# Multiplying the first in-projection block and the first MLP block one token tile at a time

## The chip, the cores and the metric

The kernel runs on all eight NeuronCores of one Trainium2 chip. Cores 0 to 3 share one die, cores 4 to 7 the other. Each core computes its part alone, and nothing is exchanged. The time is device microseconds of the slowest core.

## The reference

A small model of two layers works on x of shape 4 x 256 x 512 in fp32. Four stages each add a normalised result to the stream:

```python
x = x + _layernorm(_L0_attn_ref(_layernorm(x), W_in, conv_w, ...))   # selective state space block
x = x + _layernorm(_L0_ffn_ref(_layernorm(x), gate_w, gate_s, ...))  # gated MLP, integer weights
x = x + _layernorm(_L1_attn_ref(_layernorm(x), Wq, Wkr, ...))        # attention, 32 heads
x = x + _layernorm(_L1_ffn_ref(_layernorm(x), w1, mean_w1, ...))     # gated MLP
```

The change touches the first product of the first two stages. In the state space block it is `proj = hidden_states @ W_in.T` (512 channels to 2 x 1024), whose first half goes through a causal convolution over four tokens and SiLU, and then through `W_x` (1024 to 64). In the first MLP it is `silu((x @ gate_w.T) * gate_s) * ((x @ up_w.T) * up_s)` with 1376 rows in each weight.

## The kernel before

Two cores share one of the four sequences. Both compute the state space block and the first MLP for all 256 tokens; from attention's queries on each computes its own 128. The tokens lie in two tiles of 128. A tile holds every other run of 32 tokens, so in sequence order the tokens are 4 groups of (tile 0: 32, tile 1: 32).

**Products in two halves.** TensorE multiplies a rounded fp32 type (`fp32r`). To keep fp32 accuracy, each operand is split in a high part (rounded by ScalarE) and a low part (the rest, by VectorE or GpSimd), and a product is the sum of three: high x high, low x high, high x low (`split_product`, lines 351 to 356). In the products that change, the stationary operand is a 128x128 piece of the weights and the moving one the tokens, `xh` and `xl`, 128 channels by 256 tokens. Each product loads its stationary operand anew (rows of the engine PEld).

**Tokens.** After a layer norm, TensorE turns each tile (`turn_tokens`, line 318, four transposes), ScalarE writes its high part to `xh` and signals `t_hi` (`tokens_high`, line 331), and VectorE writes its low part to `xl` and signals `t_lo` (`tokens_low`, line 335).

**In-projection.** Sixteen blocks of 128 output channels (`in_block`, line 399): each is 4 pieces of the 512 channels times 3, that is 12 products of 256 columns. Block 0 first waits for both tiles' low parts (line 408). Block f needs its own weights split: ScalarE does the high parts (`in_high`, line 242), in its own queue between the convolution's activations: blocks 0 to 3 first, then four blocks' weights after the activations of blocks 0 and 1, four after those of blocks 2 and 3, and the last four of the convolved half after those of blocks 4 and 5 (lines 1695 to 1713). The low parts of blocks 0 to 3 are VectorE's, the later ones GpSimd's. TensorE runs blocks 0 to 7, half of the `W_x` product (line 481), block 8, and the other half, which needs all eight convolved blocks (`steps_pe`, line 477).

**First MLP.** `mlp0_pe` (line 1039) waits once for both tiles' low parts, then runs 11 blocks of gate and up, each 2 x 4 x 3 = 24 products of 256 columns, and then the down products of 512 columns. ScalarE's queue in that stage also rounds weights and takes absolute values and signs of differences that GpSimd makes of the last MLP's weights (lines 1148 to 1156), as they arrive by DMA through two buffers.

**Warm products.** `keep_warm` (line 358) multiplies a tile of ones in plain fp32, 128 x 128 by 128 columns, n times; each shows as two records. They fill TensorE's waits. Eleven stand ahead of the first transposes, five between those and the in-projection (line 1667), and six ahead of the first MLP (line 1674).

Of the kernel before, what the change touches and what calls it, by code (L numbers as in the profile page):

```python
# [24 lines left out]
BATCH, SEQ, DM = 4, 256, 512  # L25
HALVES = CORES // BATCH
OWN = SEQ // HALVES
TT = SEQ // P
KM = DM // P
# [42 lines left out]
def at_least(eng, sem, value):  # L72

    if value > 0:
        eng.wait_ge(sem, value)
# [65 lines left out]
def program(nc, D, out):  # L141
# [13 lines left out]
    x = keep("x", [P, TT, DM])  # L155
# [3 lines left out]
    xh, xl = keep("xh", [P, KM, SEQ], F32R), keep("xl", [P, KM, SEQ], F32R)  # L159
# [9 lines left out]
    bank = lambda b: ps[:, b, :]  # L169
# [66 lines left out]
    def in_part(w, f):  # L236
        return w(chunks[f // PIECES][0])[:, f % PIECES * DM:(f % PIECES + 1) * DM]
# [44 lines left out]
    def weight_ready(pe, name):  # L282
        i = index[name]
        pe.wait_ge(*hi_at(i))
        pe.wait_ge(*lo_at[i])
# [4 lines left out]
    x_added, turned, t_hi, t_lo = sem("x_added"), sem("tokens_turned"), sem("tokens_hi"), sem("tokens_lo")  # L290
# [27 lines left out]
    def turn_tokens(pe, u, n, tile, b):  # L318

        pe.wait_ge(ln_normed, normed_before(u) + 1)  # L320
        for c in range(KM):
            mm = nc.tensor.transpose(bank(b)[:, c * P:(c + 1) * P], xn[:, tile, c * P:(c + 1) * P], ident)
        mm.then_inc(turned, 1)
# [5 lines left out]
    as_seq = lambda ap: ap.rearrange("p (b t i) -> p b t i", t=TT, i=RUN)  # L329
# [21 lines left out]
    def split_product(out, wide, tall, first, last, flip=False):  # L351

        (th, tl), (mh, ml) = tall, wide
        nc.tensor.matmul(out, th, mh, start=first, stop=False)  # L354
        nc.tensor.matmul(out, th, ml, start=False, stop=False)  # L355
        return nc.tensor.matmul(out, tl, mh, start=False, stop=last)  # L356

    def keep_warm(pe, n, b):

        for _ in range(n):  # L360
            nc.tensor.matmul(bank(b)[:, 0:P], ones[:, :], ones[:, :], start=True, stop=True)  # L361
# [30 lines left out]
    in_prod, gate_prod, conv_begun, tap, conv_done, gate_done, gate_silu = (  # L392
        sem("in_products"), sem("gate_products"), sem("conv_begun"), sem("conv_tap"), sem("conv_done"), sem("gate_done"), sem("gate_silu"))
# [5 lines left out]
    def in_block(pe, f):  # L399

        part, b = divmod(f, KI)
        pe.wait_ge(in_hi, f + 1)
        if f < PIECES:
            pe.wait_ge(first_lo, f + 1)
        else:
            pe.wait_ge(in_lo, f + 1 - PIECES)
        if f == 0:
            pe.wait_ge(t_lo, TT)
        if part == 1:
            if b < 3:  # L410
                pe.wait_ge(conv_done, GATE_BANKS[b] + 1)
            elif b == 4:
                pe.wait_ge(bm_made, 1)
            elif b < 6:
                pe.wait_ge(gate_done, {3: 3, 5: 4}[b])
        dst = bank(b if part == 0 else GATE_BANKS[b])[:, 0:SEQ]
        hi, lo = (in_part(w, f).rearrange("p (k o) -> p k o", k=KM) for w in (hi_of, lo_of))
        for k in range(KM):
            mm = split_product(dst, (xh[:, k, :], xl[:, k, :]), (hi[:, k, :], lo[:, k, :]), k == 0, k == KM - 1)
        mm.then_inc((in_prod, gate_prod)[part], 1)  # L420
# [56 lines left out]
    def steps_pe(pe):  # L477
# [10 lines left out]
        for f in range(KI):  # L488
            in_block(pe, f)
# [477 lines left out]
    def out_proj_pe(pe):  # L967
        out_product(pe, 0, 5)
        out_product(pe, 1, 5)
        turn_back(pe, TILES - 1)  # L970
        for k in (6, 7):
            for t in range(TT):
                out_product(pe, t, k)
# [63 lines left out]
    X_BANKS = (5, 6)  # L1037

    def mlp0_pe(pe):
        pe.wait_ge(t_lo, 2 * TT)  # L1040
        for f in range(F0):
            name = f"gu{f // 2}"
            if f % 2 == 0:
                weight_ready(pe, name)
            at_least(pe, h_done, f - 3)
            n = min(2, F0 - f // 2 * 2)
            hi, lo = (w(name).rearrange("p (f a k o) -> p f a k o", f=n, a=2, k=KM) for w in (hi_of, lo_of))
            for a in range(2):
                for k in range(KM):
                    mm = split_product(bank(f % 4)[:, a * SEQ:(a + 1) * SEQ], (xh[:, k, :], xl[:, k, :]),  # L1050
                                       (hi[:, f % 2, a, k, :], lo[:, f % 2, a, k, :]), k == 0, k == KM - 1)
            mm.then_inc(gu_prod, 1)

        for t, lo, hi in ((0, 0, 4), (1, 0, 4), (0, 4, F0), (1, 4, F0)):
            tile = slice(t * P, (t + 1) * P)
            for f in range(lo, hi):
                name = f"down{f // 4}"
                if t == 0:
                    if f % 4 == 0:
                        weight_ready(pe, name)  # L1060
                    pe.wait_ge(h_hi, f + 1)
                    pe.wait_ge(h_lo, f + 1)
                whi, wlo = (w(name)[:, (f % 4) * DM:(f % 4 + 1) * DM] for w in (hi_of, lo_of))
                mm = split_product(bank(MLP0_BANKS[t]), (whi, wlo), (hh[:, f, tile], hl[:, f, tile]), f == 0, f == F0 - 1)
                if f == F0 - 1:
                    mm.then_inc(y_prod, 1)
                elif t == TT - 1 and f % 4 == 3:
                    mm.then_inc(rows_used, 1)
# [254 lines left out]
    def att_pe(pe):  # L1323
# [73 lines left out]
        for g in range(GROUPS):  # L1397
# [13 lines left out]
            if g > 0:  # L1411
                output(g - 1, range(HPG - 1, HPG))
            attend(g)
        keep_warm(pe, 6, Q_BANK)
        output(GROUPS - 1, range(HPG))

# [117 lines left out]

    def mlp1_pe(pe):
        keep_warm(pe, 24, 2)
        pe.wait_ge(ln_normed, normed_before(X_MLP1) + 1)
        for c in range(KM):
# [80 lines left out]
    with nc.Block() as block:  # L1619
# [40 lines left out]
        @block.tensor  # L1660
        def _(pe):
            pe.wait_ge(consts_made, 2)
            keep_warm(pe, 11, 0)
            pe.wait_ge(ident0_in, 16)
            for t in range(TT):
                turn_tokens(pe, X0 + t, t, t, (6, 7)[t])
            keep_warm(pe, 5, 0)
            steps_pe(pe)
            scan_pe(pe)
            out_proj_pe(pe)  # L1670
            keep_warm(pe, 20, 0)
            turn_tokens(pe, x_unit(END_SSM, 0), TT, 0, X_BANKS[0])
            turn_tokens(pe, x_unit(END_SSM, 1), TT + 1, 1, X_BANKS[1])
            keep_warm(pe, 6, 0)
            mlp0_pe(pe)
            keep_warm(pe, 9, 0)
            turn_tokens(pe, x_unit(END_MLP0, 0), 2 * TT, 0, X_BANKS[0])
            keep_warm(pe, 24, 0)
            turn_tokens(pe, x_unit(END_MLP0, 1), 2 * TT + 1, 1, X_BANKS[1])
            keep_warm(pe, 5, 0)  # L1680
            att_pe(pe)
            mlp1_pe(pe)
# [191 lines left out]
```

## Time and profile before

| | us |
|---|---|
| median of 3 runs | 400.31 (400.07 to 400.9) |
| the profiled execution's own time | 399.29 |
| span of its slowest core, core 3 | 397.3 |
| spans of the others | 390.5 to 395.1 |

The span goes from the first to the last instruction of a core; the time has a little around it. Times in rows are microseconds from the start of the span. Engines are PE (TensorE's products), PEld (its weight loads), ACT (ScalarE), DVE (VectorE), POOL (GpSimd) and SP (SyncE, which issues DMAs). A row of a timeline joins equal instructions that follow each other; the bracket is the idle time ahead of them and what ended it. Products are pipelined, so one is shown for longer than it holds up the next: the pace is read from the starts. PEclk is the granted clock of TensorE as a share of 2.4 GHz; ahead of the first record of a clock it shows 1.00 whatever the clock was, and there the pace of the products tells it.

### The profile page before, as it was taken

What the parts mean: (1) busy time and instruction counts of PE and PEld (TensorE: products, weight loads), DVE (VectorE), ACT (ScalarE), POOL (GpSimd) and SP (SyncE); (2) the same over time, 40 slices, a digit from 0 to 9 for tenths busy, and PEclk for the clock granted to TensorE, in tenths of its full rate; (3) what the DMA queues carried; (4) which work ended last, traced back from release to release, by engine and by line L of the source; (5) the groups of instructions that cost most, each with busy time, mean ns of one, the idle gap of its engine ahead of it and who ended that gap; (6) DMA issues with size and microseconds to landing.
All of it is one profiled execution on the core that took longest, in us unless ns stands there. A gap on an engine that the chain in (4) does not pass through costs nothing.

```text
span 397.3 us, 6147 instructions; the slowest of 8 cores (390.5 to 397.3 us)
## 1 busy us (share of the span) xinstructions
PE 357.2 (90%) x2283; PEld 314.8 (79%) x2283; DVE 299.8 (75%) x421; ACT 249.9 (63%) x473; POOL 230.0 (58%) x163
## 2 busy tenths in 40 slices
PE   7999798988899998999799999987999849999992
PEld 6968698888898887998589888766888648888840
DVE  4755899999999868668787886768689664758732
ACT  3785879977677346469643699896999755201100
POOL 1498579999998316444546436279599598000000
PEclk9899989999999999999999999998999969999998
DMA  7971950200100646999983896797889963218400
GB/s 203 327 248 45 287 202 0 107 1 2 55 0 2 211 113 206 282 325 326 308 266 164 270 318 258 247 310 289 317 308 271 322 266 119 94 48 287 143 0 26
DMA packets 14845, 75.22 MB, mean 189 GB/s; under 512 B 1616, under 2 KB 2016, under 8 KB 9184
## 3 DMA queue, kind: packets, MB, share of 16 engines
q1 hardware_dynamic: 14672, 74.77, 57.0%
q8 instruction: 18, 0.29, 0.3%
q14 instruction: 11, 0.09, 0.1%
q10 hardware_dynamic: 144, 0.07, 0.1%
HBM read 74.56 MB, written 0.28 MB: 188 GB/s over the span
## 4 chain that ended last, share of the span: by engine, by line
PE 37%; issue 19%; POOL 14%; DVE 10%; ACT 8%; DMA 8%; SPq 1%; POOLq 0%; DVEq 0%; ACTq 0%
PE psum L354 8%; PE psum L356 8%; PE psum L355 8%; POOL ssm_scratch L680 7%; DMA keep_raw<-in_w_in 4%; DMA beside_pair<-in_mlp_pair 4%; PE psum L361 3%; ACT keep_wh L261 3%; POOL beside_pair L1148 2%; PE psum L860 2%; PE psum L1347 2%; POOL ssm_scratch L668 2%; DVE work_probs L1488 2%; PE psum L1338 1%; PE psum L1359 1%
## 5 line engine op out<-in xcount | busy, mean ns | idle before, releaser
L1148 POOL TENSOR_TENSOR beside_pair<-beside_pair 128x512 f32<-128x512 f32 x42 | 69.0, 1667 | 52.2 <-DMA beside_pair<-in_mlp_pair 50.8
L680 POOL TENSOR_TENSOR ssm_scratch<-ssm_scratch,ssm_cm 128x1024 f32<-128x1024 f32 x23 | 54.7, 2387 | 9.3 <-DVE ssm_scratch L800 9.3
L261 ACT ACTIVATE keep_wh<-keep_raw 128x2048 fp32r<-128x2048 f32 (+3 forms) x31 | 57.8, 1871 | 1.5 <-PE psum L356 1.2
L271 DVE TENSOR_TENSOR keep_wl<-keep_raw,keep_wh 128x2048 fp32r<-128x2048 f32 (+3 forms) x21 | 50.6, 2415 | 7.7 <-ACT keep_wh L261 7.6
L307 POOL TENSOR_TENSOR keep_ln_small<-keep_ln_small,keep_minus_half 128x1 f32<-128x1 f32 x13 | 7.6, 586 | 81.4 <-DVE keep_ln_small L303 81.4
L271 POOL TENSOR_TENSOR keep_wl<-keep_raw,keep_wh 128x512 fp32r<-128x512 f32 x32 | 46.4, 1481 | 8.5 <-ACT keep_wh L261 8.4
L354 PE MATMUL psum<-keep_xh,keep_wh 128*128 128x256 f32 x168 | 48.6, 289 | 0.4 <-DVE keep_xl L337 0.3
L355 PE MATMUL psum<-keep_xl,keep_wh 128*128 128x256 f32 x168 | 47.7, 284 | 0.0
L356 PE MATMUL psum<-keep_xh,keep_wl 128*128 128x256 f32 x168 | 47.6, 283 | 0.0
L860 PE MATMUL psum<-keep_const,ssm_scratch 128*128 128x128 f32 x272 | 36.5, 274 | 5.9 <-POOL ssm_scratch L680 5.7
L354 PE MATMUL psum<-over_split_diag_h,over_normed_u_turned_h 128*128 128x256 f32 x112 | 35.4, 316 | 3.1 <-DVE over_normed_u_turned_l L818 2.4
L860 PEld LDWEIGHTS psum<-keep_const,ssm_scratch 128*128 128x128 f32 x272 | 30.4, 141 | 7.8 <-POOL ssm_scratch L680 6.8
L1155 ACT ACTIVATE beside_pair<-beside_pair 128x1024 f32<-128x1024 f32 x21 | 22.2, 1058 | 22.6 <-POOL beside_pair L1148 22.6
L361 PE MATMUL psum<-keep_ones 128*128 128x128 f32 x252 | 33.2, 293 | 1.0 <-POOL keep_ones L1726 1.0
L723 ACT ACTIVATE ssm_scratch<-ssm_dt,keep_vec 128x255 f32<-128x255 f32 x64 | 28.4, 501 | 8.8 <-DVE ssm_scratch L800 7.3
L361 PEld LDWEIGHTS psum<-keep_ones 128*128 128x128 f32 x252 | 32.4, 208 | 1.4 <-POOL keep_ones L1726 1.0
L354 PEld LDWEIGHTS psum<-keep_xh,keep_wh 128*128 128x128 f32 x168 | 32.1, 191 | 1.6 <-DVE keep_xl L337 0.7
L356 PE MATMUL psum<-over_split_diag_h,over_normed_u_turned_l 128*128 128x256 f32 x112 | 32.4, 289 | 0.0
L355 PE MATMUL psum<-over_raw_diag_l,over_normed_u_turned_h 128*128 128x256 f32 x112 | 32.0, 286 | 0.0
L355 PEld LDWEIGHTS psum<-keep_xl,keep_wh 128*128 128x128 f32 x168 | 31.8, 190 | 0.0
L356 PEld LDWEIGHTS psum<-keep_xh,keep_wl 128*128 128x128 f32 x168 | 31.8, 190 | 0.0
L1549 PE MATMUL psum<-keep_raw,last_own_turned 128*128 128x256 f32 x112 | 25.2, 380 | 0.8 <-ACT last_own_turned L1577 0.8
(212 smaller groups left out, 963.9 us busy)
## 6 DMA issues: line engine op xcount, KB each, us to landing
beside_pair<-in_mlp_pair SPq DMA_DIRECT2D x21, 1024.0 KB, 8.0
keep_raw<-in_mlp_pair SPq DMA_DIRECT2D x10, 1024.0 KB, 5.7
keep_raw<-in_w_q SPq DMA_DIRECT2D x8, 1024.0 KB, 10.1
keep_raw<-in_w_o SPq DMA_DIRECT2D x8, 1024.0 KB, 10.3
keep_raw<-in_w_gu SPq DMA_DIRECT2D x5, 1024.0 KB, 9.3
keep_raw<-in_w_kv SPq DMA_DIRECT2D x5, 1024.0 KB, 8.6
keep_raw<-in_w_in SPq DMA_DIRECT2D x3, 1024.0 KB, 13.5
keep_raw<-in_w_out SPq DMA_DIRECT2D x2, 1024.0 KB, 16.4
```

The source lines that it names most:

```text
L261: nc.scalar.activation(hi_of(name), raw_of(name), ACT.Copy).then_inc(w_hi, 1)
L271: ins = eng.tensor_tensor(lo_of(name)[:, part], raw_of(name)[:, part], f32(hi_of(name)[:, part]), ALU.subtract)
L354: nc.tensor.matmul(out, th, mh, start=first, stop=False)
L355: nc.tensor.matmul(out, th, ml, start=False, stop=False)
L356: return nc.tensor.matmul(out, tl, mh, start=False, stop=last)
L361: nc.tensor.matmul(bank(b)[:, 0:P], ones[:, :], ones[:, :], start=True, stop=True)
L680: nc.gpsimd.tensor_tensor(slot[h][s % 2], slot[h][s % 2], weights(4 * h, 4), ALU.mult).then_inc(weighted_pool, 1)
L723: ins = nc.scalar.activation(by_state(dst)[:, n, 1:SEQ], dt[:, s * SEQ + 1:(s + 1) * SEQ], ACT.Exp, scale=vec[:, a:a + 1])
L860: mm = nc.tensor.matmul(ps_y[:, t * P:(t + 1) * P], part[:, t * P:(t + 1) * P], ident, start=start and t == 0, stop=stop and t == TT - 1, ...
L1148: ins = nc.gpsimd.tensor_tensor(dw[i % 2][:, part], dw[i % 2][:, part], dm[i % 2][:, part], ALU.subtract)
L1155: nc.scalar.activation(dm[i % 2], dw[i % 2], ACT.Abs, accum_out=diff_sums[:, a, j:j + 1]).then_inc(d_abs, 1)
L1549: mm = nc.tensor.matmul(bank(M_BANKS[j % 2])[:, a * 256:(a + 1) * 256], own_t[:, k, :], w[:, a, k, :], start=k == 0, stop=k == KM - 1)
```

## The change

Block 0 of the in-projection and block 0 of the MLP's gate and up no longer take the 256 tokens at once. For each token tile, TensorE waits for the tile's high part, multiplies it with the high and the low weights (`tile_high`), then waits for the tile's low part and multiplies it with the high weights (`tile_low`). A product's moving operand and its output are then the tile's 128 columns, four runs of 32. The number of products doubles. The waits for the low parts of both tiles ahead of the block are gone, and of the warm products one is left ahead of the in-projection (of five) and one ahead of the first MLP (of six).

```diff
--- before.py
+++ after.py
@@ -355,6 +355,24 @@
         nc.tensor.matmul(out, th, ml, start=False, stop=False)
         return nc.tensor.matmul(out, tl, mh, start=False, stop=last)
 
+    of_tile = lambda ap, t: as_seq(ap)[:, :, t, :]
+
+    def tile_high(parts, t):
+
+        for dst, hi, lo, opens, _ in parts:
+            for k in range(KM):
+                moving = f32r_tile(xh, k, t)
+                nc.tensor.matmul(of_tile(dst, t), hi[:, k, :], moving, start=opens and t == 0 and k == 0, stop=False)
+                nc.tensor.matmul(of_tile(dst, t), lo[:, k, :], moving, start=False, stop=False)
+
+    def tile_low(parts, t):
+        for dst, hi, lo, _, closes in parts:
+            for k in range(KM):
+                mm = nc.tensor.matmul(of_tile(dst, t), hi[:, k, :], f32r_tile(xl, k, t), start=False, stop=closes and t == TT - 1 and k == KM - 1)
+        return mm
+
+    f32r_tile = lambda x, k, t: of_tile(x[:, k, :], t)
+
     def keep_warm(pe, n, b):
 
         for _ in range(n):
@@ -404,8 +422,6 @@
             pe.wait_ge(first_lo, f + 1)
         else:
             pe.wait_ge(in_lo, f + 1 - PIECES)
-        if f == 0:
-            pe.wait_ge(t_lo, TT)
         if part == 1:
             if b < 3:
                 pe.wait_ge(conv_done, GATE_BANKS[b] + 1)
@@ -415,6 +431,14 @@
                 pe.wait_ge(gate_done, {3: 3, 5: 4}[b])
         dst = bank(b if part == 0 else GATE_BANKS[b])[:, 0:SEQ]
         hi, lo = (in_part(w, f).rearrange("p (k o) -> p k o", k=KM) for w in (hi_of, lo_of))
+        if f == 0:
+            for t in range(TT):
+                pe.wait_ge(t_hi, t + 1)
+                tile_high([(dst, hi, lo, True, True)], t)
+                pe.wait_ge(t_lo, t + 1)
+                mm = tile_low([(dst, hi, lo, True, True)], t)
+            mm.then_inc(in_prod, 1)
+            return
         for k in range(KM):
             mm = split_product(dst, (xh[:, k, :], xl[:, k, :]), (hi[:, k, :], lo[:, k, :]), k == 0, k == KM - 1)
         mm.then_inc((in_prod, gate_prod)[part], 1)
@@ -1037,7 +1061,6 @@
     X_BANKS = (5, 6)
 
     def mlp0_pe(pe):
-        pe.wait_ge(t_lo, 2 * TT)
         for f in range(F0):
             name = f"gu{f // 2}"
             if f % 2 == 0:
@@ -1045,7 +1068,14 @@
             at_least(pe, h_done, f - 3)
             n = min(2, F0 - f // 2 * 2)
             hi, lo = (w(name).rearrange("p (f a k o) -> p f a k o", f=n, a=2, k=KM) for w in (hi_of, lo_of))
-            for a in range(2):
+            if f == 0:
+                both = [(bank(0)[:, a * SEQ:(a + 1) * SEQ], hi[:, 0, a, :, :], lo[:, 0, a, :, :], a == 0, a == 1) for a in range(2)]
+                for t in range(TT):
+                    pe.wait_ge(t_hi, TT + t + 1)
+                    tile_high(both, t)
+                    pe.wait_ge(t_lo, TT + t + 1)
+                    mm = tile_low(both, t)
+            for a in range(2) if f > 0 else ():
                 for k in range(KM):
                     mm = split_product(bank(f % 4)[:, a * SEQ:(a + 1) * SEQ], (xh[:, k, :], xl[:, k, :]),
                                        (hi[:, f % 2, a, k, :], lo[:, f % 2, a, k, :]), k == 0, k == KM - 1)
@@ -1664,14 +1694,14 @@
             pe.wait_ge(ident0_in, 16)
             for t in range(TT):
                 turn_tokens(pe, X0 + t, t, t, (6, 7)[t])
-            keep_warm(pe, 5, 0)
+            keep_warm(pe, 1, 0)
             steps_pe(pe)
             scan_pe(pe)
             out_proj_pe(pe)
             keep_warm(pe, 20, 0)
             turn_tokens(pe, x_unit(END_SSM, 0), TT, 0, X_BANKS[0])
             turn_tokens(pe, x_unit(END_SSM, 1), TT + 1, 1, X_BANKS[1])
-            keep_warm(pe, 6, 0)
+            keep_warm(pe, 1, 0)
             mlp0_pe(pe)
             keep_warm(pe, 9, 0)
             turn_tokens(pe, x_unit(END_MLP0, 0), 2 * TT, 0, X_BANKS[0])
```

## Rows read from the trace of the kernel before

**Rows 1.** List of cores: span, mean granted clock.

```profile
core 1: 394.8 us, clock 0.977
...
core 3: 397.3 us, clock 0.975
```

**Rows 2.** Chain of waits, core 3, first 50 us: start, length, what.

```profile
5.12 17.29 DMA keep_raw<-in_w_in
...
27.72 1.09 PE psum L481 x4
```

**Rows 3.** Timeline of TensorE, core 3: start, length, what [idle before it].

```profile
8.84 2.34 PE L361 MATMUL psum<-keep_ones 128*128 128x128 f32 x10
10.83 0.56 PE L354 MATMUL psum<-keep_xh,keep_wh 128*128 128x256 f32 x1
...
12.92 0.28 PE L354 MATMUL psum<-keep_xh,keep_wh 128*128 128x256 f32 x1
...
14.36 0.28 PE L354 MATMUL psum<-keep_xh,keep_wh 128*128 128x256 f32 x1
...
26.58 2.22 PE L481 MATMUL psum<-ssm_x_conv,early_wx 128*64 128x256 f32 x8
```

**Rows 4.** Timeline of ScalarE, core 3, 12 to 30 us.

```profile
21.60 0.73 ACT L431 ACTIVATE ssm_x_conv<-early_conv 128x256 f32<-128x256 f32 x2
22.43 2.19 ACT L249 ACTIVATE keep_wh<-keep_raw 128x512 fp32r<-128x512 f32 x4
```

**Rows 5.** Windows of core 3: stretch, length, busy (count) by engine, PEclk, DMA.

```profile
8.66:12.07 3.41, 3.41 (x19) 3.41 (x18) 2.75 (x6) 2.27 (x4) 0.00 (x0) 0.50 1.02 311
12.07:15.48 3.41, 3.41 (x30) 3.41 (x30) 1.41 (x4) 1.49 (x3) 0.00 (x0) 1.00 0.97 312
...
49.62:53.03 3.41, 3.41 (x19) 3.41 (x18) 3.20 (x4) 1.85 (x5) 1.71 (x1) 0.50 0.98 334
53.03:56.45 3.42, 3.42 (x31) 3.42 (x31) 3.42 (x4) 2.39 (x8) 2.71 (x3) 1.00 0.60 252
```

**Rows 6.** Chain of waits, core 3, 152 to 180 us.

```profile
156.84 6.15 DMA beside_pair<-in_mlp_pair
```

**Rows 7.** Timeline of TensorE, core 3, 152 to 206 us.

```profile
152.23 1.50 PE L361 MATMUL psum<-keep_ones 128*128 128x128 f32 x12
153.81 0.39 PE L354 MATMUL psum<-keep_xh,keep_wh 128*128 128x256 f32 x1
...
186.76 0.47 PE L354 MATMUL psum<-keep_wh,mlp_hh 128*128 128x512 f32 x1 [0.46 <-issue]
...
197.92 0.47 PE L354 MATMUL psum<-keep_wh,mlp_hh 128*128 128x512 f32 x1 [2.74 <-ACT keep_wh L261]
```

**Rows 8.** Timeline of VectorE, core 3, first 36 us.

```profile
8.74 0.68 DVE L337 TENSOR_TENSOR keep_xl<-psum,keep_xh 128x512 fp32r<-128x512 f32 x1
9.71 0.69 DVE L337 TENSOR_TENSOR keep_xl<-psum,keep_xh 128x512 fp32r<-128x512 f32 x1 [0.29 <-ACT keep_xh L333]
```

**Rows 9.** Timeline of TensorE, core 3, from the start.

```profile
1.03 4.73 PE L361 MATMUL psum<-keep_ones 128*128 128x128 f32 x22 [1.03 <-POOL keep_ones L1726]
```

**Rows 10.** Groups by shape, weight loads, core 3: count, busy us, mean ns, idle before.

```profile
L354 PEld LDWEIGHTS psum<-keep_xh,keep_wh 128*128 128x128 f32 x168 | 32.1, 191 | 1.6 <-DVE keep_xl L337 0.7 <-ACT keep_wh L249 0.4 <-issue 0.2
...
L1347 PEld LDWEIGHTS psum<-att_keys,work_q_turned 128*128 128x128 f32 x64 | 10.0, 194 | 1.5
```

**Rows 11.** Timeline of weight loads, core 3, 275 to 276.3 us.

```profile
275.65 0.53 PEld L1347 LDWEIGHTS psum<-att_keys,work_q_turned 128*128 128x128 f32 x4
276.09 0.10 PEld L1348 LDWEIGHTS psum<-small_mask,small_ident 128*128 128x128 bf16 x1
```

**Rows 12.** Timeline of ScalarE, core 3, 152 to 172 us.

```profile
158.99 0.46 ACT L1075 ACTIVATE mlp_mid<-psum,keep_scales 128x256 f32<-128x256 f32 x1
159.86 0.48 ACT L1075 ACTIVATE mlp_mid<-psum,keep_scales 128x256 f32<-128x256 f32 x1 [0.41 <-PE psum L356]
...
167.65 1.06 ACT L1155 ACTIVATE beside_pair<-beside_pair 128x1024 f32<-128x1024 f32 x1 [4.89 <-POOL beside_pair L1148]
```

## The prediction

> **What bounds the kernel now.** I read the list of cores first: the time is that of the slowest of eight cores, core 3, whose span is 397.3 us beside 394.8 on core 1 [rows 1]. A saving must therefore be one on core 3, and a loss on another core is free up to some 2.5 us.
>
> The chain of waits of core 3 tells what sets the first stage: the last piece of in-projection weights, issued at 5.12 us and landing at 22.41, and behind it ScalarE's rounding, the convolution and the last products of the projection to time step, B and C at 27.72 us [rows 2]. The first block's products are not in it, but they run close beside. From its first product at 10.83 TensorE has no gap up to the first two of those projections (26.58 plus four records of 0.215, so 27.44), and waits 0.28 us there [rows 2, 3]. ScalarE is through with its queue at 22.33 and goes on at 22.43, when the weights are in: 0.10 us to spare [rows 4]. It rounds later weights only after it has taken up earlier blocks, so a later TensorE is felt here after 0.10 us, and an earlier one wins nothing.
>
> The rows of windows show TensorE's clock at 1.2 GHz from 8.66 to 12.07 us and at 2.4 GHz behind it [rows 5]. Products of 256 columns start every 0.213 us at the lower level and every 0.120 at the higher (12 from 12.92 to 14.36) [rows 3].
>
> In the MLP the chain of core 3 runs through a load of the last MLP's weights (156.84 to 163 us), GpSimd's differences and ScalarE [rows 6], not through the block that changes. TensorE streams from 153.81, yet later it waits 0.46 and 2.74 us: 3.2 us to spare [rows 7].
>
> **Fewer warm products.** Four of five go ahead of the in-projection. Each is two records of 0.2 us at 1.2 GHz: ten records delay the first product from 8.84 to 10.83, two would end at 9.27 [rows 3]. The first tile's low part is there at 9.43, the second's at 10.40 [rows 8], the high parts each 0.7 earlier; with a wait for each tile none of them holds TensorE back. So the first product comes 1.56 us sooner. Ahead of the MLP five of six go: two records of 0.112 instead of twelve, so products start near 152.5, not 153.81: 1.3 us sooner [rows 7].
>
> **Twice the products at half the width.** The first in-projection block becomes 24 products of 128 columns instead of 12 of 256, the first MLP block 48 instead of 24. The trace of before has no product of this rounded type with 128 columns. Its bounds are half of a 256-column one, 0.060 us at 2.4 GHz (0.107 at 1.2), and a plain fp32 product of the same shape, the warm one, 2 x 0.112 us (2 x 0.215) [rows 7, 9]. Nearest to it stands a row between them, TensorE's weight loads. Every product loads its own 128x128 weights: 191 ns a load for the rounded type, 194 ns for the score products [rows 10]. Among the score products are narrow ones, and there the loads set the pace: four loads, two of them for products of 64 columns, start from 275.65 to 276.09, one every 0.11 us, where 64 columns need half of that [rows 11]. A load as long gives the same floor. I take the pace of the wide product for the narrow one, 0.120 us and 0.213 us: both blocks double. The order, high before low, changes no count.
>
> The Trainium skill (TensorE: Matmul & The Clock Gate, "LDWEIGHTS (loading the stationary operand)") divides a load's columns by 1.2 GHz, 107 ns here, and the 0.11 us of the row agrees. The same page ("Back-to-back issue gap") has pairs of load and product at 128 columns come every 81 ns, which speaks against the value taken: by it the MLP block would take an estimated 3.9 us and not 5.8.
>
> MLP block: 48 x 0.120 = 5.8 us from 152.5, until 158.3; before, 24 x 0.120 from 153.81, until 156.7. TensorE is 1.6 us later. ScalarE comes to the block's first activation at 158.99 anyway; the second, released by TensorE at 159.86, slips 1.6 us, and then ScalarE waits for GpSimd until 167.65, 4.89 us [rows 12]. Of TensorE's 3.2 us to spare the delay takes half. Cost on core 3: nothing; with its cover gone, 1.6 us. Neither edit issues or moves a DMA, and no queue but TensorE's changes. Behind its new waits stand only the block's own products.
>
> In-projection block: 24 x 0.213 = 5.1 us at 1.2 GHz from 9.27. Block 1 starts at 14.39 instead of 12.92, 1.47 us later, if the clock stays low that long.
>
> **The clock.** I think it does. Before the rises at 12.07 and 53.03 the engine ran warm or full-width products back to back for 3.4 us at 1.2 GHz [rows 3, 5]. Before the first rise it had run warm products from 1.03 on: 22 records at 0.213 and a last drain of 0.4 would be 4.9 us, the row has 4.73, so its last two ran fast and the rise came some 4.3 us in [rows 9]. No row shows a rise out of narrow products alone, and from 9.27 to 14.39 there would be nothing else. Full-width work starts at 14.39; I place the rise 3.4 to 4.3 us behind that. In it 16 to 20 full-width products run at 0.213 instead of 0.120 us, 0.093 more each: 1.5 to 1.9 us. I take the longer, that of the rise out of a cold start.
>
> **The sum on core 3:** block 1 late by 1.47, slow products 1.9, less 0.10 to spare on ScalarE, +3.3 us; MLP nothing. What follows hangs on the first stage one for one. The profiled execution took 399.29 us around its span of 397.3; the median, 400.31, is 1.0 above it, and I add the sum to that: 403.6 us, own range 402.8 to 404.4. A core that loses as much stays behind core 3, whose span is the longest by 2.5 [rows 1].
>
> **Rivals.**
> - *The clock rises at 12.07 as before.* For it: TensorE's instructions stand back to back from 8.84 on. Then 13 narrow products run by 12.04 and 11 more take 1.3 us; block 1 starts at 13.4, 0.5 late, 0.4 past what is to spare: 400.7 us, no change. The Trainium skill (same page, "Why this matters for your kernels") asks only that TensorE be kept continuously busy for the full clock; by it this is what happens. Chance 0.20.
> - *A rise between:* one more low stretch as long as that of 8.66, until 15.5. Five full-width products at 0.093 more: 1.47 + 0.5 - 0.1 = +1.9, 402.2 us. Chance 0.13.
> - *At 128 columns the rounded type runs at plain fp32's pace,* 0.43 and 0.223 us. Block 0: 6.5 products until 12.07 and 17.5 x 0.223 = 3.9 us, block 1 at 16.0, 3.0 past what is to spare. MLP: 48 x 0.223 = 10.7 us, until 163.2, 6.5 late, less 3.2. Sum +6.3, 406.6 us. Against it: the load rows give a floor of half that without such a rule. Chance 0.10.
> - *Faster: a narrow product costs half,* 0.107 and 0.060 us. Block 1 starts at 11.8, 1.1 us early. This decides only where the slowest core is one that waits for no transfer in this stage; on core 3 the landing at 22.41 and the load at 156.84 hold. Between 0 and -1.1 us, 399.2 to 400.3. Against it: the load rows. Chance 0.09.
> - *The MLP's delay gets through as well,* 1.6 us on top of the first rival: 402.3. For it: TensorE streams without a gap for 32 us in that stage. Against: the 3.2 us behind. Chance 0.05.
>
> **Numbers.** A measurement of this kernel tells 0.2% (0.8 us) from no change. The forecast has 0.43, the rivals 0.20, 0.13, 0.10, 0.09 and 0.05. Slower: 0.43 + 0.13 + 0.10 + 0.05 and 0.01 of the first rival, 0.72. Same: the rest of that and 0.02 of the faster case, 0.21. Faster: 0.07. The range, 400.3 to 405.0, leaves out the plain-pace case and the faster one, 0.19.
>
> **What would show it.** In the changed kernel: products of 128 columns in block 0 starting every 0.213 us (0.12 in the MLP), with loads of 190 ns; a granted clock of 0.5 past 12.07 on core 3; block 1 starting near 14.4; ScalarE taking up the weights of 22.43 some 3 us later with no wait for a transfer; the projection of 27.72 near 31; TensorE's wait ahead of 197.9 shrunk. It is wrong if the clock is 1.0 from 12.07 on, if the narrow products come every 0.06 us, or every 0.22.

## The result, and the profile of the changed kernel

The changed kernel takes **401.69 us** (median of 22 runs), the kernel before 400.21 beside it (22 runs): a ratio of 1.0042, with a 95% interval from 1.0026 to 1.0059. It is slower by 1.0 to 2.4 us, 1.7 at the middle. In some executions all cores of a die run slower, whatever the kernel; the ratios and the means over cores leave those out. The forecast had +3.3 and 403.6 us: the sign is right, the size is about twice too large.

The profiled execution took 399.61 us around a span of 397.6, so it is a milder one than the median. The list of cores shows that the slowest core is no longer core 3, but core 4, with core 1 right behind it:

```profile
core 1: 397.4 us, clock 0.980
...
core 3: 397.2 us, clock 0.983
core 4: 397.6 us, clock 0.972
...
core 6: 394.2 us, clock 0.980
```

Core 1 had a span of 394.8 before, core 3 one of 397.3 [rows 1]. Between these two executions the first lost 2.6 us and the second nothing, and on the second the whole forecast had been worked out.

**Core 1 is the forecast's case.** The rows of windows (stretch, length, then busy time and count of PE, PEld, DVE, ACT, POOL, then the granted clock, the DMA share and GB/s) around its first in-projection block:

```profile
6.24:9.65 3.41, 1.46 (x12) 1.26 (x13) 2.90 (x8) 1.37 (x3) 1.34 (x2) 1.00 0.93 239
9.65:13.06 3.41, 3.41 (x19) 3.41 (x17) 2.79 (x5) 2.13 (x4) 0.00 (x0) 0.50 0.98 300
13.06:16.47 3.41, 3.41 (x17) 3.41 (x17) 0.59 (x2) 0.56 (x1) 0.00 (x0) 0.50 0.98 316
16.47:19.90 3.43, 3.43 (x30) 3.43 (x30) 2.04 (x5) 2.87 (x6) 1.70 (x2) 1.00 1.00 329
```

The clock drops to 1.2 GHz (0.50) at 9.65, as the block begins, and stays there for two stretches, where core 3 had only one before [rows 5]. TensorE's timeline of the same core (start, length, instruction):

```profile
9.31 0.39 PE L379 MATMUL psum<-keep_ones 128*128 128x128 f32 x2
9.46 0.30 PE L365 MATMUL psum<-keep_xh,keep_wh 128*128 128x128 f32 x1
...
10.19 0.41 PE L365 MATMUL psum<-keep_xh,keep_wh 128*128 128x128 f32 x1
10.40 0.41 PE L366 MATMUL psum<-keep_xh,keep_wl 128*128 128x128 f32 x1
...
14.45 0.52 PE L354 MATMUL psum<-keep_xh,keep_wh 128*128 128x256 f32 x1
...
16.48 0.29 PE L354 MATMUL psum<-keep_xh,keep_wh 128*128 128x256 f32 x1
16.60 0.28 PE L355 MATMUL psum<-keep_xl,keep_wh 128*128 128x256 f32 x1
```

Products of 128 columns start every 0.213 us at 1.2 GHz (10.19, 10.40), what one of 256 columns takes there [rows 3]. Block 1 starts at 14.45; the forecast had 14.39. The rise follows 2.0 us later, not 3.4 to 4.3.

**Core 6 meets the block at 2.4 GHz.** The same view of the same execution:

```profile
8.52 0.30 PE L365 MATMUL psum<-keep_xh,keep_wh 128*128 128x128 f32 x1
...
8.99 0.28 PE L365 MATMUL psum<-keep_xh,keep_wh 128*128 128x128 f32 x1
9.10 0.28 PE L366 MATMUL psum<-keep_xh,keep_wl 128*128 128x128 f32 x1
...
11.96 0.36 PE L354 MATMUL psum<-keep_xh,keep_wh 128*128 128x256 f32 x1 [0.57 <-DVE keep_wl L253]
```

Here the clock was at 2.4 GHz all along, a narrow product starts every 0.11 us, and the doubled block is over so early that block 1 waits 0.57 us for the low parts of its own weights. Core 3, which met the block at 1.2 GHz before, now does the same: it starts block 1 at 12.58, after 1.41 us of waiting. Up to block 1 the doubled block costs such cores nothing. Core 0 pays behind it: it also runs block 0 at 2.4 GHz and waits, and then its clock is at 1.2 GHz from 13.28 to 16.70, in block 1 and the blocks behind it (windows):

```profile
9.87:13.28 3.41, 1.81 (x16) 1.70 (x16) 1.53 (x3) 2.12 (x4) 0.00 (x0) 1.00 1.00 315
13.28:16.70 3.42, 3.42 (x19) 3.42 (x18) 1.90 (x5) 1.75 (x4) 0.59 (x1) 0.50 0.99 302
```

**Cores 2 and 4 are the first rival's case in kind.** They meet the block at 1.2 GHz, and the clock rises inside it, among narrow products (TensorE of core 2):

```profile
9.28 0.45 PE L365 MATMUL psum<-keep_xh,keep_wh 128*128 128x128 f32 x1
...
9.95 0.41 PE L366 MATMUL psum<-keep_xh,keep_wl 128*128 128x128 f32 x1
10.17 0.37 PE L365 MATMUL psum<-keep_xh,keep_wh 128*128 128x128 f32 x1
10.37 0.27 PE L366 MATMUL psum<-keep_xh,keep_wl 128*128 128x128 f32 x1
10.48 0.28 PE L365 MATMUL psum<-keep_xh,keep_wh 128*128 128x128 f32 x1
...
12.49 0.34 PE L354 MATMUL psum<-keep_xh,keep_wh 128*128 128x256 f32 x1
```

The starts are 0.21 us apart until 10.17 and 0.11 from 10.37 on; block 1 starts at 12.49, two microseconds sooner than on core 1.

**Where the loss goes through.** ScalarE of core 1 (timeline; in brackets the idle time and its releaser):

```profile
14.76 0.56 ACT L450 ACTIVATE early_conv<-psum,keep_vec 128x256 f32<-128x256 f32 x1 [2.48 <-PE psum L371]
17.04 0.57 ACT L450 ACTIVATE early_conv<-psum,keep_vec 128x256 f32<-128x256 f32 x1 [1.71 <-PE psum L356]
...
24.69 2.19 ACT L249 ACTIVATE keep_wh<-keep_raw 128x512 fp32r<-128x512 f32 x4
```

and of core 6:

```profile
21.47 2.18 ACT L249 ACTIVATE keep_wh<-keep_raw 128x512 fp32r<-128x512 f32 x4
```

On core 1 ScalarE waits twice for TensorE and takes up the last weights at 24.69, without a wait for a transfer, 3.2 us after core 6 and 2.3 after 22.43, where core 3 had them before [rows 4]. The first product that closes the stage's normalisation (L522, which waits for the projection) stands 3.2 us apart as well, on core 1 and on core 6:

```profile
31.61 0.58 PE L522 MATMUL psum<-keep_const,early_sq 64*128 64x4 f32 x4 [0.56 <-ACT early_sq L556]
```

```profile
28.39 0.57 PE L522 MATMUL psum<-keep_const,early_sq 64*128 64x4 f32 x4 [0.56 <-ACT early_sq L556]
```

Its start is the measure that I use below for what the first stage loses ("the end of stage one").

**The MLP block** of core 1, as a row of windows: 48 narrow products and two records more in 5.3 us, all at 2.4 GHz.

```profile
154.30:159.60 5.30, 5.30 (x50) 5.30 (x49) 4.93 (x7) 5.13 (x6) 4.52 (x4) 1.00 0.56 234
```

How late it makes what follows is read on one core, before and after. ScalarE of core 3 writes the second tile's high part (L333) in the kernel before (first line) and in the changed one (second); the third line is its second activation in the changed one, which TensorE releases:

```profile
152.43 0.60 ACT L333 ACTIVATE keep_xh<-psum 128x512 fp32r<-128x512 f32 x1 [0.39 <-PE psum L322]
```

```profile
152.84 0.60 ACT L333 ACTIVATE keep_xh<-psum 128x512 fp32r<-128x512 f32 x1 [0.39 <-PE psum L322]
...
161.30 0.47 ACT L1105 ACTIVATE mlp_mid<-psum,keep_scales 128x256 f32<-128x256 f32 x1 [1.45 <-PE psum L356]
```

That activation came at 159.86 before [rows 12], 7.43 us behind the high part, and now comes 8.46 behind it: the block is 1.0 us late. Core 1 gives the same (8.45 for 7.43). The wait that had 2.74 us ahead of 197.92 [rows 7] is 1.38 on core 3 now (first line). Core 1 had 1.37 there before (second line) and has it still (third line):

```profile
197.22 0.47 PE L354 MATMUL psum<-keep_wh,mlp_hh 128*128 128x512 f32 x1 [1.38 <-ACT keep_wh L261]
```

```profile
196.33 0.47 PE L354 MATMUL psum<-keep_wh,mlp_hh 128*128 128x512 f32 x1 [1.37 <-ACT keep_wh L261]
```

```profile
198.45 0.47 PE L354 MATMUL psum<-keep_wh,mlp_hh 128*128 128x512 f32 x1 [1.37 <-ACT keep_wh L261]
```

In all, TensorE's waits among the down products go from 3.20 to 1.58 us on core 3 and from 2.45 to 1.37 on core 1, so on these two the delay is covered.

### The profile page after: what moved, and what is told of

Its sections match the earlier page's. It is cut to its first block, busy times and chain, and to the rows that moved or that the text cites. A ratio compares the mean times of both kernels' runs of the same rounds, so it can differ in the third digit from the quotient of the medians.

```text
span 397.6 us, 6183 instructions; the slowest of 8 cores (392.7 to 397.6 us)
## 1 busy us (share of the span) xinstructions
PE 359.9 (91%) x2301; PEld 318.2 (80%) x2301; DVE 294.0 (74%) x421; ACT 249.5 (63%) x473; POOL 226.2 (57%) x163
## 4 chain that ended last, share of the span: by engine, by line
PE 30%; issue 19%; POOL 15%; DMA 12%; DVE 11%; ACT 9%; SPq 1%; POOLq 0%; DVEq 0%; ACTq 0%
DMA beside_pair<-in_mlp_pair 8%; PE psum L354 7%; POOL ssm_scratch L704 7%; PE psum L356 7%; PE psum L355 6%; DMA keep_raw<-in_w_in 5%; POOL beside_pair L1178 3%; PE psum L379 3%; ACT keep_wh L261 2%; DVE work_probs L1518 2%; PE psum L884 2%; POOL ssm_scratch L692 2%; ACT beside_signs L1186 1%; POOL keep_wl L278 1%; ACT beside_pair L1185 1%
## 5 line engine op out<-in xcount | busy, mean ns | idle before, releaser
L1178 POOL TENSOR_TENSOR beside_pair<-beside_pair 128x512 f32<-128x512 f32 x42 | 65.1, 1573 | 59.2 <-DMA beside_pair<-in_mlp_pair 57.9
L271 DVE TENSOR_TENSOR keep_wl<-keep_raw,keep_wh 128x2048 fp32r<-128x2048 f32 (+3 forms) x21 | 53.1, 2532 | 7.9 <-ACT keep_wh L261 7.8
L354 PE MATMUL psum<-keep_xh,keep_wh 128*128 128x256 f32 x156 | 45.3, 290 | 0.3 <-DVE keep_xl L337 0.3
L355 PE MATMUL psum<-keep_xl,keep_wh 128*128 128x256 f32 x156 | 44.8, 287 | 0.0
L356 PE MATMUL psum<-keep_xh,keep_wl 128*128 128x256 f32 x156 | 44.8, 287 | 0.0
L379 PE MATMUL psum<-keep_ones 128*128 128x128 f32 x234 | 31.7, 297 | 1.0 <-POOL keep_ones L1756 1.0
L379 PEld LDWEIGHTS psum<-keep_ones 128*128 128x128 f32 x234 | 31.0, 212 | 1.5 <-POOL keep_ones L1756 1.0
L354 PEld LDWEIGHTS psum<-keep_xh,keep_wh 128*128 128x128 f32 x156 | 30.4, 195 | 0.9 <-DVE keep_xl L337 0.5
L355 PEld LDWEIGHTS psum<-keep_xl,keep_wh 128*128 128x128 f32 x156 | 30.0, 192 | 0.0
L356 PEld LDWEIGHTS psum<-keep_xh,keep_wl 128*128 128x128 f32 x156 | 30.0, 192 | 0.0
```

The lines of the kernel that those rows point to most:

```text
L271: ins = eng.tensor_tensor(lo_of(name)[:, part], raw_of(name)[:, part], f32(hi_of(name)[:, part]), ALU.subtract)
L1178: ins = nc.gpsimd.tensor_tensor(dw[i % 2][:, part], dw[i % 2][:, part], dm[i % 2][:, part], ALU.subtract)
```

## The experiments

The experiments were measured in three groups (1 to 4; 5 to 8; 9 to 12), each beside its own runs of the kernel before. Letters in the expectations stand for theories: A (and D) puts the loss in the first stage, on cores that meet block 0 at 1.2 GHz; B in the delay of the MLP; C in the missing warm products; E in the doubled block by itself, at any clock.

**1. The in-projection's part alone.** The MLP's block and its six warm products as before.

```diff
 # against the changed kernel, in mlp0_pe and the main list
+        pe.wait_ge(t_lo, 2 * TT)
-            if f == 0:
...
-            for a in range(2) if f > 0 else ():
+            for a in range(2):
...
-            keep_warm(pe, 1, 0)   # ahead of the MLP
+            keep_warm(pe, 6, 0)
```

> Only the in-projection's first block by token tile, with one warm product ahead of it; the MLP and its six warm products as before. Theory A (the first stage carries the loss: its block doubles, and on cores whose clock is low it costs up to 3 us): the mean span of the cores up by 1.0 to 1.3 us, the kernel by 1.0 to 1.7. Theory B (the MLP's later TensorE carries it): the first stage costs under 0.4 us and the kernel is within 0.5 us of before.

Measured: 402.2 us beside 399.68, ratio 1.0065 (1.0035 to 1.0095). All of the loss is there, and 2.5 us are more than the 1.0 to 1.7 that theory A expected of the kernel; the mean core loses 1.2, as expected. In its profile three of eight cores (2, 4 and 5) stay at 1.2 GHz past 12 us, until 16.7, 18.8 and 17.2, and end stage one at 31.8 to 32.4.

**2. The MLP's part alone.** Block 0 of the in-projection and its five warm products as before.

```diff
+        if f == 0:
+            pe.wait_ge(t_lo, TT)
...
-            mm.then_inc(in_prod, 1)
-            return
...
-            keep_warm(pe, 1, 0)   # ahead of the in-projection
+            keep_warm(pe, 5, 0)
```

> Only the MLP's first block by token tile, with one warm product ahead of it; the in-projection as before. Theory A (what TensorE has to spare in the MLP covers 1.3 us): within 0.4 us of before. Theory B (the delay gets through on cores whose TensorE has no gap in the MLP): 0.6 to 1.5 us slower.

Measured: 399.09 us, ratio 0.999 (0.997 to 1.001). No cost of the MLP's doubled block shows: at most 0.4 us by the interval, less than theory B's 0.6 to 1.5, which falls.

**3. Fewer warm products alone.** Both blocks in full width and in the old order.

```diff
 # against the kernel before
-            keep_warm(pe, 5, 0)
+            keep_warm(pe, 1, 0)
...
-            keep_warm(pe, 6, 0)
+            keep_warm(pe, 1, 0)
```

> Before, with one warm product instead of five and of six, both blocks full width. Theory A (width is what costs): no slower than before, 0 to 0.4 us faster, as the first product starts when the second tile's low part is there, 10.4 instead of 10.8 us. Rival theory C (the missing warm products let the clock stay low, and that is the loss): 1 us or more slower, with low clock past 12 us on some cores.

Measured: 400.98 us, ratio 1.0033 (1.0006 to 1.0061). This is slower by 1.3 us with not one narrow product in it, where theory A expected no loss: it is what theory C had expected. Seven of eight cores stay at 1.2 GHz until 14 to 15.9 us, and four also show a stretch of 1.2 GHz of 3.4 us between 153.9 and 159.1, from about the MLP's first block on. Stage one ends at 30.07 in the mean of the eight cores.

**4. High tokens first, in full width,** with one warm product at each place. It has the order of the change without its width.

```diff
 # against the changed kernel, in in_block; the MLP's block likewise
-                tile_high([(dst, hi, lo, True, True)], t)
...
+            pe.wait_ge(t_hi, TT)
+            for k in range(KM):
+                nc.tensor.matmul(dst, hi[:, k, :], xh[:, k, :], start=k == 0, stop=False)
+                nc.tensor.matmul(dst, lo[:, k, :], xh[:, k, :], start=False, stop=False)
+            pe.wait_ge(t_lo, TT)
...
```

> The order high tokens ahead of low ones and the fewer warm products, but full width: 12 and 24 products of 256 columns, the high ones after both tiles' high parts, the low ones after both low parts. Theory A: the first in-projection product at 9.7 instead of 10.8 us, the MLP's at 153 instead of 153.8, nothing doubled: 0.3 to 1.0 us faster than before where no transfer holds the first stage, 0 to 0.8 us over all. Theory B and C: as e3.

Measured: 400.56 us, ratio 1.002 (0.9988 to 1.0051). It lies between, and its interval holds both "no change" and the whole loss; of theory A's gain of 0 to 0.8 us it leaves room for 0.5. Stage one ends at 29.57 in the mean.

**5. The change with all its warm products back** (5 and 6 in place of 1 and 1).

> The change with five and six warm products left in, as before. Theory D (the clock, by whether a core meets block 0 at 1.2 GHz with nothing dense ahead of it): the warm products keep the rise where it was, the cores' mean span 0.4 to 0.8 us above before, the kernel 0.3 to 1.0 us. Theory E (the doubled block costs by itself, whatever the clock does): as the change, 1.5 to 2.2 us slower.

Measured: 400.0 us beside 398.27, ratio 1.0038 (1.001 to 1.0066). The warm products don't buy the loss back, so the missing ones (C) can't be all of it. The 1.5 us of the ratio lie above theory D's 0.3 to 1.0 and at the edge of theory E's 1.5 to 2.2; the interval (0.4 to 2.6) holds both. In the profile one core of eight is hit, and harder than any before: core 7 starts block 1 at 16.58, stays at 1.2 GHz until 20.5 and ends stage one at 34.55. The other seven end it at 29.6 in the mean.

**6 and 7. A cold start.** The first eleven warm products left out, in the changed kernel and in the kernel before. Every core then comes to its first products of block 0 at 1.2 GHz in the changed kernel. The pair differs in the whole change, its narrow products and its fewer warm ones.

```diff
-            keep_warm(pe, 11, 0)
```

> The change without the eleven warm products ahead of the first transposes, so that every core meets block 0 at 1.2 GHz. Theory D: what was forecast for core 3 now holds for nearly all: block 1 starts at 14.4, the first RMS product near 32, the cores' mean span 2.5 to 3.5 us above before and the kernel 2.5 to 4. Theory E: as the change, about 1.3 on the mean and 1.5 to 2.2 on the kernel.

> Before without the eleven warm products: control of the run above. The five left and the full-width block are dense, so the clock rises some 4 us after 9 us. Theory D: 1 to 2 us slower than before, 1 to 2 us faster than the tiled one. Theory E: the difference to the tiled one is 1.3 us on the mean of the cores.

Measured: 402.36 us (6 runs), ratio 1.0097 (1.0062 to 1.0132), with the change; 399.84, ratio 1.0037 (1.0016 to 1.0058), without. On seven of eight cores of the first, stage one ends at 31.8 to 33.4 us, and on the eighth, core 5, whose clock rose to 2.4 GHz at 9.96 us, among the first narrow products, at 28.37. Its mean is 31.98, that of the second 28.94. So once all cores meet the block at 1.2 GHz, the stage loses 3.0 us, the forecast's 3.3 nearly whole, and the kernel takes 2.5 us more than the old one with the same cold start.

**8 and 11. A longer warm start:** 17 first warm products instead of 11, in the changed kernel and in the kernel before.

```diff
-            keep_warm(pe, 11, 0)
+            keep_warm(pe, 17, 0)
```

> The change with seventeen warm products ahead of the first transposes instead of eleven, so that every core meets block 0 at 2.4 GHz. Theory D: narrow products every 0.11 us on all cores, block 1 near 12 us, where its own weights hold it, the first RMS product at 28.5 to 29.5; mean span and kernel within 0.6 us of before. Theory E: as the change, 1.5 to 2.2 us slower.

> Before with seventeen warm products ahead of the first transposes. Theory D: cores that had low clock at block 0 (two to four of eight in the profile of before) gain up to 1 us there, the others nothing: mean span 0 to 0.5 us below, kernel 0 to 0.8 us faster. Theory E gives no change.

Measured: 398.85 us, ratio 1.001 (0.9986 to 1.0034), and 398.85, ratio 1.0012 (0.9987 to 1.0037). With the longer start the doubled blocks can't be told from the old ones. All eight cores of the first profile run block 0 at 2.4 GHz. A price of the doubled block by itself, of the 1.5 to 2.2 us of theory E, would have stayed; the first interval leaves room for 1.4 us of it at most. Theory D's gain for the kernel before (0 to 0.8 us) doesn't show in the second.

**9. Still narrower:** the MLP's first block in 96 products of 64 columns.

```diff
+                for h in range(2):
+                    cut = slice(2 * h, 2 * h + 2)
...
-                    tile_high(both, t)
+                    half_high(both, t)
-                    mm = tile_low(both, t)
+                    mm = half_low(both, t)
```

> The change with each token tile of the MLP's first block cut once more, into products of 64 columns, 96 in all instead of 48. If the weight load sets the pace, they come every 0.11 us as those of 128 columns do, and the block takes 10.7 us. If the columns do, every 0.06 to 0.08 us and 5.4 to 7.7 us.

Measured: 412.27 us, one run, beside 398.09. The timeline and the windows of core 1 hold two findings:

```profile
151.73 0.28 PE L383 MATMUL psum<-keep_xh,keep_wl 128*128 128x64 f32 x1
151.84 0.28 PE L382 MATMUL psum<-keep_xh,keep_wh 128*128 128x64 f32 x1
151.96 0.28 PE L383 MATMUL psum<-keep_xh,keep_wl 128*128 128x64 f32 x1
152.07 0.28 PE L382 MATMUL psum<-keep_xh,keep_wh 128*128 128x64 f32 x1
```

```profile
153.30:156.70 3.40, 3.40 (x33) 3.40 (x32) 3.33 (x5) 3.26 (x5) 2.65 (x3) 1.00 0.02 5
156.70:163.50 6.80, 6.80 (x35) 6.80 (x33) 4.19 (x2) 1.38 (x3) 2.30 (x2) 0.50 0.93 336
163.50:170.40 6.90, 6.90 (x34) 6.90 (x35) 0.48 (x1) 0.48 (x1) 2.71 (x3) 0.51 0.61 239
170.40:173.80 3.40, 3.40 (x31) 3.40 (x30) 0.48 (x1) 2.13 (x2) 0.00 (x0) 1.00 0.00 0
```

First, a product of 64 columns starts every 0.11 us too. Half the columns at the same pace: the columns don't set it. That the load does, which each product brings, is what rows 11 speak for; no run takes the load away and keeps the product. Second, from 156.7 to 170.4 the clock is at 1.2 GHz (0.50), although TensorE is busy 3.40 of 3.40 us ahead of it and without a gap all through. All eight cores fall in that block, for 13.7 to 23.9 us.

**10 and 12. Full width, high tokens first, with three and four warm products kept;** 17 first warm products in the one, 11 in the other.

```diff
 # against experiment 4
-            keep_warm(pe, 1, 0)
+            keep_warm(pe, 3, 0)
...
-            keep_warm(pe, 1, 0)
+            keep_warm(pe, 4, 0)
```

> Full width, high tokens first, seventeen warm products ahead of the first transposes, three ahead of the in-projection and four ahead of the MLP. By theory D every core meets block 0 at 2.4 GHz with nothing doubled: mean span 0 to 0.6 us below before, kernel 0 to 1 us faster. If the first stage is held by the weights' landing on most cores, as it is on several in these profiles, within 0.4 us of before.

> As the run with seventeen, but with the eleven of before: full width, high tokens first, three and four warm products. Theory D: the gap between the third warm product (near 9.7 at high clock) and the products is short, so the clock mostly rises as before; within 0.6 us of before, and 0 to 0.8 us slower than with seventeen. If missing warm products cost as in the run with one left, 1 us slower than before.

Measured: 398.63 us beside 398.09, ratio 1.0019 (0.9995 to 1.0043), and 397.44, ratio 0.999 (0.996 to 1.002). In full width no cost of the order shows, nor one of fewer warm products as long as three and four stay. The gain of up to 1 us that theory D expected of the first of the two doesn't show either. No version is clearly ahead of the kernel before.

**All executions, core by core.** The spans of the eight cores, as means over executions. All rows but the second are of experiments 1 to 4 and the 30 executions of the kernel before beside them; the second is of the 21 executions that gave the result, and the kernel before had a median 0.5 us higher beside those (400.21 for 399.68).

| | mean core | spread between cores (sd) | slowest core |
|---|---|---|---|
| before | 394.82 | 1.92 | 397.56 |
| changed | 396.14 | 2.51 | 399.61 |
| in-projection's part alone | 396.00 | 2.95 | 399.91 |
| MLP's part alone | 395.12 | 1.66 | 397.15 |
| fewer warm products alone | 395.75 | 2.06 | 398.70 |

The rows that can be set beside each other are those of one group: with the in-projection's part the mean core loses 1.2 us and the slowest of eight 2.35, with the MLP's part 0.3 and nothing, with fewer warm products alone 0.9 and 1.1. The in-projection's part makes cores slower unevenly, and the metric takes the unlucky one. Experiment 5, narrow products with all warm ones, loses 1.0 us on the mean core beside its own group.

The profiles say which. In three of them (the changed kernel, experiments 1 and 9) the first stage is the changed one, on 24 cores in all. Eleven are at 1.2 GHz within the first 0.3 us of block 0. Six of these stay there far past 12 us and end stage one at a mean of 32.15; on the other five the clock rises 1.1 to 1.7 us into the block. They and the 13 that start the block at 2.4 GHz end stage one at 29.44. The kernel before and experiment 2, 16 cores, end it at 28.98. So a core that is hit loses 3.2 us, one that is not 0.5, and the mean of the 24 is +1.1.

**A second loss, further on.** The slowest core of the changed kernel's profile, core 4, isn't one of the six. It ends stage one at 30.08 and then has a stretch of 1.2 GHz (windows):

```profile
27.60:31.02 3.42, 2.11 (x12) 1.38 (x12) 1.17 (x4) 2.26 (x6) 2.65 (x4) 1.00 0.11 40
31.02:34.43 3.41, 3.41 (x18) 3.41 (x17) 0.23 (x1) 1.69 (x4) 3.07 (x3) 0.50 0.01 2
```

From the end of stage one to the MLP's first product it takes 124.8 us, where core 3 takes 122.6. Such a stretch begins between 29.6 and 31.1 us on seven of the 48 cores whose in-projection block is narrow (profiles of the changed kernel and of experiments 1, 5, 6, 8 and 9) and on none of the 64 others. Core 0's stretch at 13.28 is alike in that: three of the 48 have one behind block 0, and none of the 64. Full width with one warm product (experiments 3 and 4) is among the 64, so both go with the narrow block; why is not shown. In experiment 8 the three cores that have it are the three slowest.

## Why the prediction was half right

**Held.** A narrow product has the pace of the wide one, so the doubled blocks last nearly twice as long; the weight load, the forecast's reason, fits and wasn't tested by itself. At 2.4 GHz it came every 0.112 us in place of my 0.120, at 1.2 GHz every 0.213. The weight loads of core 1 by shape (count, busy us, mean ns, idle):

```profile
L365 PEld LDWEIGHTS psum<-keep_xh,keep_wh 128*128 128x128 f32 x24 | 5.6, 233 | 0.0
```

233 ns is the mean over both clock levels; the wide products' loads took 191 [rows 10]. Had the product's columns set the pace, those of experiment 9 would have come every 0.03 us, a quarter of the wide one's 0.120. That removes the rivals with half the cost and with the plain type's 0.223. The Trainium skill (TensorE: Matmul & The Clock Gate, "LDWEIGHTS (loading the stationary operand)") works out at 107 ns a load, and the 0.112 us agree. By the Trainium skill (same page, "Back-to-back issue gap"), pairs of load and product at 128 columns come every 81 ns; for this rounded type the measured 112 decide.

**Held, its size apart.** The MLP's delay came out at 1.0 us (1.6 forecast; 0.4 of the difference is the pace, 0.112 for 0.120 on 48 products), and on cores 1 and 3 what TensorE had to spare later covered it. Experiment 2 shows no loss of the kernel from it; 0.3 us on the mean core may be one.

**Held, on the six cores where it applies.** Core 1 is the example: the clock did not rise during the narrow products, block 1 started at 14.45 (forecast 14.39), ScalarE came 2 to 3 us late to the last weights without waiting for a transfer, and the stage ended 3.2 us late, for 3.3. The Trainium skill (same page, "Why this matters for your kernels") asks for TensorE to be kept continuously busy. Core 1 from 9.65 to 16.47 and all cores of experiment 9 were busy without a gap at 1.2 GHz, so that alone is not enough here.

**Failed: the clock terms of the sum (1.47 and 1.9 us), which were booked for the core that sets the time.** They rest on two steps. The first is the starting level: I read core 3's 1.2 GHz from 8.66 to 12.07 [rows 5] as a property of the kernel, though it was one of one execution of one core. In the profile of the changed kernel core 3 stood at 2.4 GHz at that point and lost nothing to the clock in the block, while core 1, whose clock had been high there before, lost 2.6 us of span. The second is that the clock, once low, stays low through the narrow products ("I think it does"). Of the 11 cores of 24 that were at 1.2 GHz as the block began, six stayed there. On the other five the clock rose inside the block and block 1 started at 12.35 to 13.23, which is the first rival (13.4). So the forecast (0.43) and the first rival (0.20) were not alternatives for the kernel but for each core, and a third case, the start at 2.4 GHz, was in neither.

"A core that loses as much stays behind core 3" failed with the first step: core 3 didn't lose, and core 1 passed it (397.4 for 397.2). "One for one" held per core, as far as experiment 1 shows it: the three cores hit have a mean span of 397.8, the five others 394.7, 3.1 less. But the kernel's time is the slowest of a mixture, where one core in four is hit. With the whole change it lost 1.7 us and not 3.3. Experiments 6 and 8 move the mixture to its two ends, seven cores of eight hit with 2.5 us over the same cold start without the change, and a loss too small to tell with the longer warm start.

The rival with a rise between has the nearest number, 402.2 for 401.69, and that is chance: on no core of the 24 did the clock rise out of the block between 11.2 and 16.4, so its way of losing 1.9 us was seen on none.

**Failed, smaller:** the four warm products ahead of the in-projection were booked as a pure gain of 1.56 us in TensorE's start. It did start that much sooner (8.74 for 10.31 as a mean over cores). But in experiment 3 that edit, with the one ahead of the MLP, loses 1.3 us by itself, with seven of eight cores at 1.2 GHz until 14 us and more. The rise that I placed 3.4 to 4.3 us behind the first full-width product came after 2.0 on core 1 (16.47 less 14.45), and after 2.1 to 4.6 on the other five cores hit.

**What stays open.** How the loss divides between narrow products and missing warm ones: experiments 3, 4 and 5 give 1.0033, 1.002 and 1.0038, with intervals that overlap. The end of stage one divides it no better: 30.07, 29.57 and 30.21 in their profiles, for 30.12 on the 24 cores with both and 28.98 before, so in experiments 3 and 5, one execution each, either edit by itself costs there about what the two cost together. No run has narrow products, all warm ones and a cold start. Why the level at about 9 us differs between cores and executions of one program: ahead of its fall at 9.65 core 1's TensorE was busy for 1.46 of 3.41 us, core 6's for 2.40 of the same stretch, and no run varies that alone. And some of the 0.5 us of the cores that are not hit: their last weights landed as late as 23.4 us against 22.4 before (core 3 waits for them until 23.28). That may be the earlier products' doing or a difference between executions; experiment 2, whose first stage is the old one, has a landing at 23.29. Cores also showed single stretches of 1.2 GHz at about 197 to 200 us, in kernels of full width too (experiments 3, 4, 7 and 10), that no theory here had foreseen: with one, core 7 of the changed kernel took 53.1 us from the MLP's first product to the last down product with the high half, core 3 50.9 without.

## What to carry to other kernels

Where every product loads its own weights, cutting 256 moving columns in two nearly doubled the block here, and cutting them in four did so again and was followed by a long stretch at half clock: start early on a part of the data only if what stands behind it has the slack for twice the time. Warm products ahead of such a block may be part of its price (experiment 3), so take them out in steps and count the cores whose clock stays low. On a program of eight cores read the clock of every core, in more than one execution, before carrying one core's level into a sum: what differs between cores enters the time through the slowest.

## What the runs showed of the hardware

- Instructions that stand back to back don't by themselves hold the clock up. Products of 64 columns every 0.11 us, at 2.4 GHz and without a gap, were followed by a fall to 1.2 GHz on eight cores of eight (13.7 to 23.9 us long); those of 128 columns in the same place, in the changed kernel, on none.
- The products of 64 columns cost twice: at the same 0.11 us each they do half the columns, and the fall then takes full-width products from 0.12 to 0.213 us. Experiment 9 added 48 products, some 5.3 us at full clock, and the kernel took 14.2 us more than the one before (one run), where the change itself takes 1.7.
- In the rows of windows the granted clock shows 1.00 ahead of the first record of it. Core 0 of experiment 6, the first wide blocks, behind block 0:

```profile
14.66:18.07 3.41, 3.41 (x18) 3.41 (x18) 0.96 (x3) 1.37 (x4) 0.00 (x0) 1.00 0.94 331
18.07:21.50 3.43, 3.43 (x30) 3.43 (x30) 2.52 (x8) 3.10 (x8) 3.34 (x3) 1.00 1.02 348
```

Both rows say 1.00, but 18 products in 3.41 us are the pace of 1.2 GHz, and 30 that of 2.4. Where the two disagree, the count of products is the one to trust.
